# Sharing the packing of upper triangles among GpSimd, ScalarE and VectorE

**Profiler page.** One profiled execution on the slowest core, in us unless ns is written; L12 is line 12 of the kernel. 1 busy time (PEld: TensorE's weight loads), 2 busy tenths in 40 slices (PEclk: granted clock), 3 DMA queues, 4 the chain that ended last, 5 costly groups with the idle time before them and its releaser, 6 DMA issues.

```text
span 250.9 us, 14953 instructions
## 1 busy us (share of the span) xinstructions
PE 207.2 (83%) x6144; PEld 197.2 (79%) x6144; DVE 162.4 (65%) x178; ACT 137.0 (55%) x273; POOL 211.6 (84%) x594
## 2 busy tenths in 40 slices
PE   2896979999999999999999999999899898910000
PEld 2795879999999999999999999999899797900000
DVE  0064767777777777777684958668493929489600
ACT  3563636666666666666666666666646664505000
POOL 1000498999999999999999999999999999999990
PEclk9999999999999999999999999999999999985555
DMA  6999869999999999999999999999999997051335
GB/s 255 415 411 363 289 237 314 363 413 377 413 393 408 386 415 418 393 414 398 415 388 415 393 409 404 415 407 405 407 348 404 368 408 200 3 128 36 81 85 165
DMA packets 22671, 83.80 MB, mean 334 GB/s; under 512 B 3137, under 2 KB 3745, under 8 KB 22657
## 3 DMA queue, kind: packets, MB, share of 16 engines
q1 hardware_dynamic: 18816, 68.15, 69.3%
q0 software_dynamic: 3840, 15.49, 18.9%
HBM read 67.11 MB, written 16.52 MB: 333 GB/s over the span
## 4 chain that ended last, share of the span: by engine, by line
POOL 78%; PE 11%; issue 4%; DMA 3%; DVE 1%; SPq 0%; POOLq 0%
POOL upper L122 45%; POOL lower L122 22%; POOL out L105 11%; PE gram_ps L193 7%; PE xt_ps L180 4%; DMA x_sb<-x 3%; DVE square L253 1%; SPq L153 0%; DVE gram_sb L244 0%; POOLq L57 0%
## 5 line engine op out<-in xcount | busy, mean ns | idle before, releaser
L219 ACT COPY xt_sb<-xt_ps 128x512 f32<-128x512 f32 x256 | 131.8, 599 | 84.1 <-PE xt_ps L180 84.1
L122 POOL COPY upper<-square 128x252 f32<-128x252 f32 (+20 forms) x272 | 133.4, 491 | 27.7 <-DVE square L253 27.7
L193 PE MATMUL gram_ps<-xt_sb 128*64 128x64 f32 x4096 | 134.7, 224 | 5.1 <-DVE gram_sb L244 3.4
L193 PEld LDWEIGHTS gram_ps<-xt_sb 128*64 128x64 f32 x4096 | 125.7, 139 | 9.9 <-DVE gram_sb L244 3.9
L244 DVE COPY gram_sb<-gram_ps 128x512 f32<-128x512 f32 x128 | 82.3, 675 | 44.1 <-PE gram_ps L193 44.1
L253 DVE STREAM_TRANSPOSE square<-gram_sb 128x2048 f32<-128x2048 f32 x32 | 74.0, 2312 | 28.9 <-POOL upper L122 27.6
L180 PE MATMUL xt_ps<-ident,x_sb 64*128 64x64 f32 x2048 | 80.4, 229 | 7.9 <-DMA x_sb<-x 5.6
L180 PEld LDWEIGHTS xt_ps<-ident,x_sb 64*128 64x128 f32 x2048 | 71.5, 142 | 12.9 <-issue 8.5
L122 POOL COPY lower<-square 128x124 f32<-128x124 f32 (+19 forms) x256 | 73.4, 287 | 0.0
L105 POOL DMA_DIRECT2D out<-upper x30 | 16.1, 540 | 4.7 <-POOL upper L122 4.4
L105 POOL DMA_DIRECT2D out<-lower x30 | 16.1, 541 | 0.0
## 6 DMA issues: line engine op xcount, KB each, us to landing
x_sb<-x SPq DMA_DIRECT2D x128, 512.0 KB, 7.2
out<-upper POOLq DMA_DIRECT2D x30, 380.0 KB, 6.1
out<-lower POOLq DMA_DIRECT2D x30, 124.0 KB, 7.1
out<-upper SPq DMA_DIRECT2D x4, 190.0 KB, 2.4
out<-lower SPq DMA_DIRECT2D x4, 62.0 KB, 1.9
```

Source lines behind the costliest of these rows:

```text
L122: copy(dst, src).then_inc(done, 1)
L193: last = nc.tensor.matmul(gram_ps[h * F:(h + 1) * F, k % GS, :, m], xb, xb, start=True, stop=True)
L219: nc.scalar.copy(dst, xt_ps[:, (2 * k + half) % TS, :, :].rearrange("d t c -> d c t")).then_inc(moved, 1)
```

**Starting point.**

| what | before |
|---|---|
| median of 3 runs | 252.48 us |
| the profiled run, timed / its span | 252.72 / 250.9 us |
| GpSimd (POOL) busy | 211.6 us, 84% |
| TensorE (PE) busy | 207.2 us, 83% |
| VectorE (DVE) busy | 162.4 us, 65% |
| ScalarE (ACT) busy | 137.0 us, 55% |
| share of GpSimd in the chain that ended last | 78% |
| moved by DMA | 83.80 MB, mean 334 GB/s |

**Reference program.**

```python
_IU, _JU = np.triu_indices(64, k=1)
gram = jnp.einsum('bfd,bgd->bfg', x, x)     # x: (2048, 64, 128) float32
return gram[:, _IU, _JU]                    # (2048, 2016)
```

**Change tried.** ScalarE packs the first nine upper rows (five pieces) of every store group but the last. It does so between its moves for later units: two pieces after the moves of the sixth unit of the next store group, two after those of the eighth, and one after those of the second unit of the store group after that. GpSimd packs the other upper rows and all lower ones. A piece now waits for the engine's piece before it of the same half, rather than for the one two back in the list. VectorE, before it writes a `square` buffer again, and GpSimd, before it stores, wait for both. ScalarE unrolls two turns of its loop, not one. Of the last two single groups, ScalarE packs both lower halves and the second-last group's first nine upper rows, GpSimd that group's other upper rows, and VectorE the last group's upper half. The sync engine stores each as it comes.

```diff
-    BOTH = [piece for pair in zip(UPPER, LOWER) for piece in pair] + [UPPER[-1]]
+    FIRST = rows_of(0, 0, 9)
+    REST = rows_of(0, 9, HF)
+    MIXED = [piece for pair in zip(REST, LOWER) for piece in pair] + LOWER[len(REST):]
+    NF, NP = len(FIRST), len(MIXED)
+    FIRST_AT = {5: (0, 1), 7: (2, 3), 9: (4,)}
...
             for n, (half, i, count) in enumerate(pieces):
+                if only is not None and n not in only:
+                    continue
...
-                if before is not None:
-                    eng.wait_ge(done, before + n - apart + 1)
-                elif n >= apart:
-                    eng.wait_ge(done, n - apart + 1)
+                same = [m for m in range(n) if pieces[m][0] == half]
+                if same:
+                    eng.wait_ge(done, before + same[-1] + 1)
...
-                pack(pool, nc.gpsimd.tensor_copy, packed, n * NP if n else None, s, 0, SG, BOTH, 2)
+                pack(pool, nc.gpsimd.tensor_copy, packed, n * NP, s, 0, SG, MIXED)
                 pool.wait_ge(packed, (n + 1) * NP)
+                pool.wait_ge(packed_first, (n + 1) * NF)
...
-            pack(pool, nc.gpsimd.tensor_copy, packed, (STORES - 1) * NP, QS - 1, 0, SG - 1, BOTH, 2)
+            pack(pool, nc.gpsimd.tensor_copy, packed, (STORES - 1) * NP, QS - 1, 0, SG - 1, REST)
...
+            def pack_first(turn, n, g1, only=None):
+                if known(turn) and turn * QS + n < 0:
+                    return
+                act.wait_ge(padded, 1)
+                act.wait_ge(swapped, (turn * QS + n) * SG + g1)
+                if not (known(turn) and turn + n // QS == 0):
+                    act.wait_ge(stored[n % QS], 64 * (turn + n // QS))
+                pack(act, nc.scalar.copy, packed_first, (turn * QS + n) * NF, n % QS, 0, g1, FIRST, only)
+
             def body(turn):
                 for k in range(BODY):
                     for half in range(2):
                         move_half(turn, k, half)
+                    for behind, only in FIRST_AT.items():
+                        if k % SU == behind % SU:
+                            pack_first(turn, k // SU - 1 - behind // SU, SG, only)
-            turns(act, body)
+            body(0)
+            body(1)
+            with act.Fori(2, TURNS) as turn:
+                body(turn)
+            t, s = TURNS - 1, QS - 1
+            pack_first(t, s - 1, SG, FIRST_AT[9])
...
+            pack(act, nc.scalar.copy, packed_low[0], 0, s, 0, 1, LOWER)
+            pack_first(t, s, 1)
             act.wait_ge(swapped, GROUPS)
-            pack(act, nc.scalar.copy, packed_low, None, QS - 1, SG - 1, SG, LOWER, 1)
+            pack(act, nc.scalar.copy, packed_low[1], 0, s, 1, 2, LOWER)
...
                     dve.wait_ge(packed, (turn * QS + s - QS + 1) * NP)
+                    dve.wait_ge(packed_first, (turn * QS + s - QS + 1) * NF)
```

More of the change, by code:

```diff
@@ L44, in build, with rows_of @@
     SQ = HF * F + HF
-    UPPER = [(0, i, 2) for i in range(0, HF - 2, 2)] + [(0, HF - 2, 1), (0, HF - 1, 1)]
-    LOWER = [(1, i, 2) for i in range(0, HF - 2, 2)] + [(1, HF - 2, 1)]
-    BOTH = [piece for pair in zip(UPPER, LOWER) for piece in pair] + [UPPER[-1]]
-    NP = len(BOTH)
+    def rows_of(half, first, end):
+        return [(half, i, min(2, end - i)) for i in range(first, end, 2)]
+    UPPER = rows_of(0, 0, HF - 2) + [(0, HF - 2, 1), (0, HF - 1, 1)]
+    LOWER = rows_of(1, 0, HF - 2) + [(1, HF - 2, 1)]
+    FIRST = rows_of(0, 0, 9)
[3 more added lines that the diff above has]
+    FIRST_AT = {5: (0, 1), 7: (2, 3), 9: (4,)}
     x_units = x.rearrange("(u b) (g t) d -> u (b g) (t d)", b=UB, t=FPP)
@@ L84, in build @@
         packed = sem("packed")
+        packed_first = sem("packed_first")
         packed_up = sem("packed_up")
-        packed_low = sem("packed_low")
+        packed_low = [sem(f"packed_low{a}") for a in range(SG)]
         stored = [sem(f"stored{s}") for s in range(QS)]
@@ L106, in store_half, with pack @@
                               rows[q0:q0 + BLK, s, g0:g1, :]).then_inc(done, 16)
-        def pack(eng, copy, done, before, s, g0, g1, pieces, apart):
+        def pack(eng, copy, done, before, s, g0, g1, pieces, only=None):
             for n, (half, i, count) in enumerate(pieces):
+                if only is not None and n not in only:
+                    continue
                 rows, j0 = ((upper, 0), (lower, HF))[half]
-                if before is not None:
-                    eng.wait_ge(done, before + n - apart + 1)
-                elif n >= apart:
-                    eng.wait_ge(done, n - apart + 1)
+                same = [m for m in range(n) if pieces[m][0] == half]
+                if same:
+                    eng.wait_ge(done, before + same[-1] + 1)
                 width = F - 1 - j0 - i
@@ L158, in _ @@
             t, s = TURNS - 1, QS - 1
[L159 to L163, removed]
+            sp.wait_ge(packed_low[0], len(LOWER))
+            store_half(sp, stored_last, t, s, 0, 1, 1)
+            sp.wait_ge(packed, (STORES - 1) * NP + len(REST))
+            sp.wait_ge(packed_first, STORES * NF)
+            store_half(sp, stored_last, t, s, 0, 1, 0)
+            sp.wait_ge(packed_low[1], len(LOWER))
+            store_half(sp, stored_last, t, s, 1, 2, 1)
             sp.wait_ge(packed_up, len(UPPER))
-            store_half(sp, stored_last, t, s, SG - 1, SG, 0)
+            store_half(sp, stored_last, t, s, 1, 2, 0)
             for s in range(QS):
@@ L224, in body @@
                         move_half(turn, k, half)
-            turns(act, body)
-            act.wait_ge(padded, 1)
+                    for behind, only in FIRST_AT.items():
[7 more added lines that the diff above has]
+            pack_first(t, s - 1, SG, FIRST_AT[9])
+            act.wait_ge(swapped, GROUPS - 1)
+            act.wait_ge(stored[s], t * 64)
+            pack(act, nc.scalar.copy, packed_low[0], 0, s, 0, 1, LOWER)
+            pack_first(t, s, 1)
             act.wait_ge(swapped, GROUPS)
-            act.wait_ge(stored[QS - 1], (TURNS - 1) * 64)
-            pack(act, nc.scalar.copy, packed_low, None, QS - 1, SG - 1, SG, LOWER, 1)
+            pack(act, nc.scalar.copy, packed_low[1], 0, s, 1, 2, LOWER)
         @block.vector
@@ L267, in _ @@
             dve.wait_ge(stored[QS - 1], (TURNS - 1) * 64)
-            pack(dve, nc.vector.tensor_copy, packed_up, None, QS - 1, SG - 1, SG, UPPER, 1)
+            pack(dve, nc.vector.tensor_copy, packed_up, 0, QS - 1, SG - 1, SG, UPPER)
 _IN = "r_x"
```

**Effect.** Faster: a run takes 7.2% less time than it did.

The changed kernel takes 234.47 us (median of four runs, 233.53 to 234.89) against 252.53 us: 18.1 us less, a ratio of 0.9279 (95% interval 0.9254 to 0.9304). The profile is of the run of 233.53 us, the shortest of the four; its span is 231.6 us, and the spans of the other three are 232.5 to 233.0.

The account below looks back on a forecast made before the run. GpSimd bounds the kernel before, TensorE after: TensorE's end at 216.8, plus 3.1, VectorE's 8.9, 0.3 and 3.4 make 232.5 us; 1.7 over the span and 0.8 for stalls give 235.0 us, range 231.5 to 240.5.

Parts of the forecast that it names:

- The main cause: GpSimd's packing per store group: 13.8 us falls by 2 to 11.8, below TensorE's 12.8, so TensorE sets the pace.
- ScalarE's pieces cost nothing: Between ScalarE's moves: two pieces, about 1 us, fit its idle 1.14 us per pair; a small excess is absorbed.
- the way to a slower kernel: ScalarE's three insertions per group each hold up TensorE 0.5 us beyond idle: 22 us, about 255 us; chance of slower 0.04.
- who ends last: End of packing: VectorE last at 228.8 us after 8.9 us of rows; GpSimd near 225, ScalarE near 227.
- TensorE's end: End of TensorE's work: 220.2 us less the 3.4 us lost to GpSimd's lag, so 216.8 us.
- The allowance for stalls of ScalarE's longer code: Added to the run time for stalls of ScalarE's longer code: 0.8 us.

**Why the prediction was right, and what it missed.**

The forecast was 235.0 us, in a range of 231.5 to 240.5; measured were 234.47 us.

**The main cause, right.** The forecast said that GpSimd, which packed every store group in 13.8 us, holds up the kernel; that without nine wide rows it needs 11.8 us, below TensorE's 12.8; and that TensorE then sets the pace. In the changed kernel GpSimd works about 11.9 us per group, waits for VectorE, and stores every 12.7 us. Fifteen store groups at 1.1 us less make 16 us: GpSimd's last full stores are out at 221.3 us in place of 237.3, and this is the main cause of the 18.1 us. With the shared packing alone, the end left as before, the kernel took 237.89 us, 14.7 us less than before; with only the end split it took 248.43 us and the period stayed 13.8 us. With seven rows on ScalarE in place of nine it took 234.35 us, no slower, which shows that GpSimd's work no longer counts once it is below TensorE's. The gain per group was saved up as GpSimd's lag and paid at the end: it fell due only in small part in TensorE's time (2.7 us earlier) and mainly behind it, where the 30.7 us to the end of the span became 14.0.

**ScalarE's pieces cost nothing, right, though mis-sized.** The forecast put two pieces at about 1 us and let them vanish in 1.1 us of idle time per pair and some slack behind it. They took 1.3 us, more than the idle time. The rows of the changed kernel on ScalarE show what that did:

```profile
93.87 2.06 ACT L233 COPY xt_sb<-xt_ps 128x512 f32<-128x512 f32 x4 [1.04 <-PE xt_ps L194]
95.79 1.34 ACT L133 COPY upper<-square 128x252 f32<-128x252 f32 x2
97.04 2.05 ACT L233 COPY xt_sb<-xt_ps 128x512 f32<-128x512 f32 x4
98.95 1.31 ACT L133 COPY upper<-square 128x236 f32<-128x236 f32 x2
```

The moves at 97.04 come 3.17 us after those at 93.87, as ever, only without idle time ahead. Larger lumps are not free: with all five pieces in one place (3.1 us) TensorE's steps of 3.17 us grew to 3.6 and 3.7 twice per group and the kernel took 246.88 us. That is the mechanism which the forecast named as the way to a slower kernel (22 us on top, which with its own sum makes 257 us rather than its 255); the spacing of the pieces keeps it away. The forecast did not mention that GpSimd's stores would wait for ScalarE's last piece (8.4 us in ten waits): this cost nothing, as with seven rows on ScalarE these waits are gone and the time is the same.

**The step that failed: who ends last.** The forecast let VectorE end last, with 8.9 us for the last group's upper rows as before, at 228.8 us, and ScalarE near 227. VectorE took 5.89 us and ended at 226.6; ScalarE ended last, at 227.4. Before, VectorE's first piece alone took 3.66 us, and the forecast carried that over. That is not the whole of it: with the shared packing alone, the end left as before, the first piece took 0.36 us, and still VectorE needed 8.21 us, about 0.49 us for each further piece against 0.34 in the changed kernel. In that kernel GpSimd packed beside VectorE for the whole time, in the changed one only until 225.8 us. That the work of GpSimd beside them makes VectorE's pieces longer or shorter is argued from this, not shown. The groups of VectorE by shape, first of the kernel before, then of the changed one (busy us, mean ns, idle time before):

```profile
L122 DVE COPY upper<-square 128x126 f32<-128x126 f32 x1 | 3.7, 3657 | 0.1
...
L122 DVE COPY upper<-square 128x90 f32<-128x90 f32 x1 | 0.2, 249 | 0.0
```
```profile
L133 DVE COPY upper<-square 128x126 f32<-128x126 f32 x1 | 0.4, 382 | 0.1
...
L133 DVE COPY upper<-square 128x90 f32<-128x90 f32 x1 | 0.3, 341 | 0.0
```

**TensorE's end, 0.8 us off.** The forecast took away the 3.4 us that TensorE had waited for VectorE and came to 216.8 us; it was 217.6. The waits did go, but four loads came late and took 1.7 us. With half the store bytes the late loads were gone and TensorE ended at 216.4.

**The allowance for stalls of ScalarE's longer code, 0.8 us, shows in no run.** In the changed kernel ScalarE was idle for 44.7 us ahead of its moves, 44.5 of them waiting for TensorE. TensorE's early gaps in which it waits for nothing that the profile shows were 2.3 and 1.7 us before, and the longest two are 2.3 and 1.4 us after.

**The total, in part luck.** The packing ended at 227.4 us, 1.4 us ahead of the sum's 228.8 (VectorE 3.0 us shorter, TensorE's end 0.8 us later, ScalarE 0.8 us behind VectorE); the last store was issued at 228.3, 0.9 us after it in place of 0.3, as another pair of stores went first. So the span of the profiled run came out at 231.6 us where the sum had 232.5; the other three runs had 232.5 to 233.0, so a difference of this size is within their spread. A run took 1.8 to 1.9 us over its span, where the forecast had 1.7. The total is close because errors cancel: 3.0 us too much for VectorE and 0.8 us for stalls that don't show stand against 0.8 us at TensorE's end, 0.8 us for ScalarE and 0.6 us ahead of the last store.

**What to carry to other kernels.**

Where one engine lags a little in each of many stages, buffers hide it and the bill comes after the producer has ended: compare its period per stage with that of the next slowest engine, and take off it just what brings it below. Work put on an engine that feeds the critical one is free only in lumps that fit its idle gap plus the slack that its consumer leaves behind it: here that was about 2.1 us by estimate (a lump of 3.1 less the 0.95 that it cost), 1.1 of it the gap, and the same total in one lump gave back 12 of 18 us. Don't carry the duration of an instruction into the sum where it was an outlier in the profile before, nor that of a row of copies where the change alters what another engine does beside them.

**What the runs showed of the hardware.**

VectorE's first piece of the last group took 3.66 us before, and 3.59 us with only the end split. In both it started while GpSimd was copying piece on piece without idle time. In the changed kernel it started while GpSimd issued stores, and took 0.38 us; in the other four kernels it started so too, and took 0.28 to 0.36 us. The Trainium skill, on its page "SBUF — State Buffer", section "Who interferes with whom", says that VectorE copies can enter a mode with two ports, one pair of which GpSimd uses as well, and that whichever issues first holds it for its whole instruction. The late first piece agrees with that only in part: its wait of some 3.3 us (3.66 less 0.38) is longer than any one GpSimd copy beside it (0.51 us at most), so it lasted over several of them. No run moved that start alone, so the cause is argued, not shown.

ScalarE's copies out of `square` are slow for their size. Its groups by shape in the changed kernel:

```profile
L133 ACT COPY upper<-square 128x252 f32<-128x252 f32 x15 | 10.0, 664 | 0.0
...
L133 ACT COPY upper<-square 128x110 f32<-128x110 f32 x15 | 6.3, 418 | 0.1
```

That is 1.7 ns for each further element ((664 - 418) / 142), while a move of 512 elements from PSUM takes 599 ns. The pieces read with a step of 32 elements within a row; whether that is the reason was not tried. The Trainium skill, on its page "ScalarE: Activation LUTs", section "What ACT_TABLE_LOAD costs", gives 186 ns and 0.833 ns per element for an instruction with immediate scale and bias. As an estimate from that, 512 elements take 613 ns, which agrees with the moves; 252 elements would take 396 ns, and here the 664 ns measured decide.
